# The k products of a channel mix in three F32R products, and three steps of the step loop reordered, in a fused attention and channel-mix kernel

## The chip, the cores and the metric

The kernel runs on one core of one Trainium2 chip. The metric is the device time of one execution in microseconds (us); lower is better. The kernel before took 117.43 us, the median of three runs (117.34 to 117.43). TensorE (PE), VectorE (DVE), ScalarE (ACT), GpSimd (POOL) and SyncE (SP, which issues DMAs here) each run their own list of instructions in order, and wait for each other by semaphores.

## The reference

For each of 8 batches of 512 tokens with 128 features, a layer norm with modulation, self-attention with f as query, key and value, a gated residual, a second modulated layer norm, and a channel mix that looks one token back. Cut to what matters:

```python
mod = (silu(c) @ wmod).reshape(8, 6, 1, 128)          # sa, ca, ga, sb, cb, gb
h = layernorm(x) * (1 + ca) + sa
f = h @ W + b
e = f @ f.T + clip(|i - j|, 0, 10) * 0.01              # 512 x 512 a batch
x = x + ga * (softmax(e) @ f)
h = layernorm(x) * (1 + cb) + sb
x_prev = h shifted by one token, zeros in front
xr = mu_r * h + (1 - mu_r) * x_prev
xk = mu_k * h + (1 - mu_k) * x_prev
r = sigmoid(xr @ W_r.T);  k = xk @ W_k.T
x = x + gb * (r * (square(relu(k)) @ W_v.T))
```

## The kernel before

The batches go through a software pipeline. A loop of steps t = -1 to 7 is written out once for each engine, by hand and in the order in which that engine is to work; no scheduler moves anything. In step t the attention of batch t runs, beside it the first part of batch t + 1 (norm, projection), and the channel mix of batches t - 1 and t - 2. `is_mixed(b)` is true for batches 0 to 6; batch 7, `LAST`, has its own code in halves after the loop, and step 7 its own order on TensorE (`last_step`).

On TensorE a middle step has this order, with the names that the profile shows:

- the scores of batch t into four banks E (L853, L858, L859): F32 numbers are split into a high part, `fT_hi`, and a low part, `fT_lo`, both of type F32R, and three F32R products, high by high, low by high, high by low, are summed. ScalarE makes `fT_hi`, GpSimd the rest `fT_lo` (L329);
- four transposes each: `xn` of the next batch (pv<-ident,xn, called xnT), `fT` (bank_a<-ident,fT, called ftok), and the normalised second input `xn2` of batch t - 1 (bank_c<-ident,xn, called h2T, function `h2T_of`);
- one transpose of the negated row maxima (L893, called nmx), for which VectorE must have finished the four maxima of the scores and split them;
- v of batch t - 2 (pv<-wv_g,kaT), the shift of the scores by their maxima (L904), the projection of batch t + 1 (L790), and softmax times f (L918, called pv);
- k of batch t - 1 (L776, `k_of`), one F32 product of 512 columns, then r of the same batch (bank_c<-ffn_wT,xrT, `r_of`), which writes the bank C that h2T wrote before it.

A F32 product shows in the trace as two MATMUL records, an F32R product as one. Bank C is freed for the next h2T by ScalarE's tanh of r (L372).

ScalarE's order in a middle step: modulation of hT (L348), two activations for u of the previous token (L405), four exponentials (L357), fT (L352) and fT_hi (L353), four normalisations of xn (L342), relu and square for k (L362, L365), two normalisations of xn2, the tanh, two more of xn2. Its instructions overlap a little: one starts before the one ahead ends.

GpSimd's order: the gated W_v (L302), the reciprocal deviations of batch t + 2 (L258 to L263), the sum for the output, ys (L306, `add_mix`), fT_lo (L329), and twice the reciprocal deviations and shifts for xn2 of batch t, one chain of four small instructions for each half (ve L258, nm L259, rstd L261, sh L263); the normalisations of xn2 on ScalarE wait for these. In the end, for batch 7, VectorE does that normalisation (L513), and waits for GpSimd's L250 and L252.

VectorE has the maxima (L583), nmx (L641, L643), ftok (L589), nmx_row (L652), batch statistics (L487, L493), xkT and xrT (L523, L528), gv (L537), and the residual with its statistics (L675 to L493).

Of the kernel before, what the change touches and what calls it, by code (L numbers as in the profile page):

```python
# [5 lines left out]
ALU = mybir.AluOpType  # L6
# [6 lines left out]
P = 128  # L13
# [8 lines left out]
def adaln_attention_channelmix_kernel(  # L22
# [26 lines left out]
    with ExitStack() as ctx:  # L49
        def sb(name, shape, dt=F32):  # L50
            return ctx.enter_context(nc.sbuf_tensor(name, shape, dt))
# [4 lines left out]
        def sem(name):  # L56
# [59 lines left out]
        u = sb("u", [P, B, 2, S + 1])  # L116
        xkT = sb("xkT", [P, S])
        xrT = sb("xrT", [P, S])
        krT = sb("krT", [P, S])
# [37 lines left out]
            sem(n) for n in ("dve_st2", "dve_mv2", "dve_last_xn2", "pool_ve2", "pool_rstd2", "pool_sh2"))  # L157
        pe_h2T_for_r = sem("pe_h2T_for_r")
        act_xn2, pe_h2T, act_u, dve_xk, dve_xr, pool_one_less, pool_mix = (
            sem(n) for n in ("act_xn2", "pe_h2T", "act_u", "dve_xk", "dve_xr", "pool_one_less", "pool_mix"))  # L160
# [77 lines left out]
        def _(pool):  # L238
# [70 lines left out]
            pool.wait_ge(dve_const, 1)  # L309
            rstd1_of(0)  # L310
            for t in STEPS:
                if t == 0:
                    mix_columns()
                if is_mixed(t - 2):
                    gated_wv(t - 2)
                if t + 2 < B:
                    if t + 2 == 1:
                        pool.wait_ge(dve_xn0, 2)
                    at_least(pool, act_xn, t + 1)
                    rstd1_of(t + 2)  # L320
                if t == LAST:
                    gated_wv(LAST - 1)
                if is_mixed(t - 2):
                    add_mix(t - 2)
                if 0 < t + 1 < B:

                    pool.wait_ge(act_fT_hi, t + 3)
                    pool.wait_ge(pe_scores, NT * (t + 1))
                    pool.tensor_tensor(fT_lo[:], fT[:], fT_hi[:].bitcast(F32), ALU.subtract).then_inc(pool_fT_lo, 1)  # L329
                if 0 <= t:  # L330
                    rstd2_of(t)
# [4 lines left out]
        def _(act):  # L336
# [71 lines left out]
            for t in STEPS:  # L408
                if t == 0:
                    act.wait_ge(pe_gate0, 1)  # L410
                    act.copy(gates[:, 0].rearrange("p g d -> p (g d)"), O[0][:, 2 * D:4 * D]).then_inc(act_gate0, 1)

                if 0 < t + 1 < B:
                    act.wait_ge(pe_xnT, t + 3)
                    act.wait_ge(pe_fT, t + 2)
                    modulate(hT[:], O[1][:], t + 1, 0, act_hT)
# [12 lines left out]
                if t == 1:  # L429

                    act.wait_ge(dve_xk, 1)
                    previous_token(0, slice(0, S), C[:], 0, range(1, 2))
                if 0 < t + 1 < B:
                    act.wait_ge(pe_fT, t + 3)
                    act.wait_ge(pe_ftok, t + 1)
                    if t == 0:
                        act.wait_ge(dve_fT_lo0, 2)
                    at_least(act, pool_fT_lo, t)
                    f_parts(fT[:], fT_hi[:], A[:])
# [4 lines left out]
                if t == 0:  # L444
                    act.wait_ge(pe_wT, 1)
                    act.copy(ffn_wT[:], C[:, 0:3 * P].rearrange("p (n d) -> p n d", n=3)).then_inc(act_wT, 1)
                if is_mixed(t - 1):
                    squared_relu(t - 1, slice(0, S), k_bank(t - 1)[:])
                if 0 <= t < LAST:
                    at_least(act, pe_h2T, t)  # L450
                    act.wait_ge(pool_sh2, 2 * t + 1)
                    normalize(xn2, t, blocks(0), rstd2, sh2, act_xn2)
                if is_mixed(t - 1):
                    tanh(t - 1, slice(0, S), C[:])
# [15 lines left out]
        def _(dve):  # L470
# [46 lines left out]
            def mixed_tokens(n, b, cols, src):  # L517

                if n == 0:
                    dve.wait_ge(pool_mix, 6)  # L520
                dve.wait_ge(act_u, 2 * (n + 1) if n > 0 else 1)
                at_least(dve, pe_k, min(n, LAST))
                dve.scalar_tensor_tensor(xkT[:, cols], src, now[:, 0, b:b + 1], u[:, b, 0, cols], ALU.mult,  # L523
                                         ALU.add).then_inc(dve_xk, 1)
# [185 lines left out]
        def _(pe):  # L710
# [61 lines left out]
            def k_of(b):  # L772
                pe.wait_ge(dve_xk, b + 1)
                if b + 2 < B:
                    pe.wait_ge(act_fT_hi, b + 4)
                pe.matmul(k_bank(b)[:], wkT, xkT[:], start=True, stop=True).then_inc(pe_k, 1)  # L776

# [69 lines left out]
            for t in STEPS:  # L847
# [12 lines left out]
                if t == LAST:  # L860
                    last_step()
                    continue
                if 0 < t:
                    pe.wait_ge(act_xn, t + 1)
                    pe.wait_ge(dve_x1, NT * t)
                    each_block(range(NT), lambda j: O[1][:, blk(j)], lambda j: xn[:, j], ident[:], pe_xnT, True)
# [15 lines left out]
                if t == 0:  # L882
# [4 lines left out]
                    each_block(range(3), lambda n: C[:, blk(n)], lambda n: ffn_w[:, n], ident[:], pe_wT, True)  # L887
                if is_mixed(t - 1) and t > 1:
                    h2T_of(t - 1)
                if 0 < t:  # L890
                    pe.wait_ge(dve_x1, NT * t)
                    pe.wait_ge(dve_nmx, t + 1)
                    pe.transpose(O[0][:, 0:P].bitcast(F32R), nmx[:], ident_r[:]).then_inc(pe_nmx, 1)  # L893
                if t == 1:
                    h2T_of(0)
                if is_mixed(t - 2):
# [25 lines left out]
                if is_mixed(t - 1):  # L922
                    k_of(t - 1)
                    r_of(t - 1)

# [56 lines left out]
```

## Time and profile before

| | before |
|---|---|
| median of the runs | 117.43 us |
| the profiled execution, whole | 117.49 us |
| its span, first to last instruction | 115.7 us |
| TensorE busy | 108.8 us, 94% |
| VectorE, ScalarE, GpSimd busy | 90.2, 85.0, 56.9 us |
| granted TensorE clock | 1.0 in all slices |
| DMA, mean over the span | 51 GB/s |
| chain that ended last | PE 87%, DVE 5%, issue 2%, ACT 2%, POOL 1% |

The profiled execution is 0.06 us above the median; 1.79 us of it lie outside the span. Busy shares are averages over the whole span. The chain that ended last is followed back from the last instruction: at each step to what released it, or to the instruction before it on its engine. Where it stays on one engine for long, that engine sets the pace there. A step of the loop shows in it as one period of TensorE's list.

### The profile page before, as it was taken

The numbers are of one execution on the slowest core, as the hardware profiler recorded it, in microseconds if no ns is written. First come the engines' busy times: TensorE is split into PE (matmuls) and PEld (weight loads), VectorE is DVE, ScalarE is ACT, GpSimd is POOL, SyncE is SP. The second block draws the span as 40 slices with busy tenths as digits, with TensorE's granted clock in tenths as the row PEclk, the third lists the DMA queues.
The fourth block names the chain that finished last, engine by engine and source line by source line (L and its number), as shares of the span: only waits on it lengthen the run. The fifth ranks groups of instructions, "written<-read, shape, count | busy, mean of one in ns | idle before, by whom it ended". The sixth has DMA issues, their size and how long they took to land.

```text
span 115.7 us, 2294 instructions
## 1 busy us (share of the span) xinstructions
PE 108.8 (94%) x695; PEld 87.9 (76%) x695; DVE 90.2 (78%) x331; ACT 85.0 (73%) x171; POOL 56.9 (49%) x128
## 2 busy tenths in 40 slices
PE   4999999998999999999999999999999999899980
PEld 4655669884978598878888788869786988787960
DVE  4786983889569977797969966997598578978672
ACT  3456579658997897889797888789778747843870
POOL 5514068721684098507970598139830684143340
PEclk9999999999999999999999999999999999999999
DMA  3860189500000003000300020000300030011006
GB/s 81 252 167 0 35 306 311 130 0 0 3 0 0 0 8 91 0 3 0 91 6 0 0 67 23 0 0 6 90 3 0 0 99 0 0 55 35 0 0 181
DMA packets 9963, 5.91 MB, mean 51 GB/s; under 512 B 848, under 2 KB 9696, under 8 KB 9952
## 3 DMA queue, kind: packets, MB, share of 16 engines
q1 hardware_dynamic: 9792, 5.65, 17.1%
q10 hardware_dynamic: 160, 0.14, 0.4%
q8 instruction: 5, 0.08, 0.3%
q14 instruction: 6, 0.05, 0.2%
HBM read 3.68 MB, written 2.11 MB: 50 GB/s over the span
## 4 chain that ended last, share of the span: by engine, by line
PE 87%; DVE 5%; issue 2%; ACT 2%; POOL 1%; POOLq 0%; DVEq 0%
PE pv L918 22%; PE scores L858 7%; PE scores L853 7%; PE bank_a L790 6%; PE scores L859 6%; PE pv L727 6%; PE bank_c L727 5%; PE bank_a L776 4%; PE bank_a L725 3%; PE pv L725 3%; PE bank_c L725 2%; PE bank_a L826 2%; PE scores L904 2%; PE bank_c L720 2%; PE pv L826 2%
## 5 line engine op out<-in xcount | busy, mean ns | idle before, releaser
L918 PEld LDWEIGHTS pv<-ftok,pT 128*128 128x128 f32 x224 | 26.0, 191 | 3.8 <-issue 3.7
L918 PE MATMUL pv<-ftok,pT 128*128 128x129 f32 x224 | 26.5, 276 | 0.0
L583 DVE CUSTOM_DVE_ANT_0 scores<-scores,bias 128x512 f32<-128x512 f32 x32 | 21.3, 715 | 6.6 <-PE scores L859 6.6
L342 ACT ACTIVATE xn<-xs,sh,rstd 128x128 f32<-128x128 f32 x56 | 23.9, 498 | 2.4 <-POOL sh L263 2.2
L261 POOL TENSOR_TENSOR rstd<-ve,neg_half 128x2 f32<-128x2 f32 (+1 forms) x21 | 16.9, 805 | 1.8
L258 POOL TENSOR_SCALAR ve<-mv 128x2 f32<-128x2 f32 (+1 forms) x21 | 4.0, 192 | 26.2 <-DVE mv L493 25.2
L357 ACT ACTIVATE pT<-scores 128x512 f32<-128x512 f32 x28 | 14.5, 603 | 1.7 <-PE scores L904 1.7
L487 DVE BATCH_NORM_STATS2 st<-xs 128x6 f32<-128x128 f32 x64 | 14.8, 282 | 1.2 <-DMA xs<-in_L_attn_x_dram 0.6
L853 PE MATMUL scores<-fT_hi 128*128 128x512 f32 x32 | 13.2, 412 | 0.0
L306 POOL TENSOR_TENSOR ys<-xs,gv 128x512 f32<-128x512 f32 x7 | 8.9, 1275 | 8.2 <-DVE gv L537 8.2
L858 PE MATMUL scores<-fT_hi,fT_lo 128*128 128x512 f32 x32 | 12.6, 395 | 0.0
L859 PE MATMUL scores<-fT_lo,fT_hi 128*128 128x512 f32 x32 | 12.6, 393 | 0.0
L405 ACT ACTIVATE u<-bank_c,modT,before 128x512 f32<-128x512 f32 x14 | 10.3, 776 | 2.2 <-PE bank_c L725 1.7
L727 PEld LDWEIGHTS bank_c<-ffn_wT,xrT 128*128 128x128 f32 x56 | 7.4, 192 | 3.3 <-issue 3.3
L329 POOL TENSOR_TENSOR fT_lo<-fT,fT_hi 128x512 fp32r<-128x512 f32 x7 | 8.9, 1274 | 1.4 <-ACT fT_hi L353 1.4
L679 DVE SCALAR_TENSOR_TENSOR xs<-pv,rl,xs 128x128 f32<-128x128 f32 x30 | 9.1, 346 | 0.5
L348 ACT ACTIVATE hT<-pv,modT 128x512 f32<-128x512 f32 x7 | 5.4, 774 | 4.1 <-PE pv L725 4.1
L675 DVE RECIPROCAL rl<-pv 128x2 f32<-128x2 f32 x15 | 2.5, 168 | 7.4 <-PE pv L918 6.5
L790 PE MATMUL bank_a<-hT,wa 128*128 128x512 f32 x14 | 7.8, 640 | 0.4 <-ACT hT L348 0.2
L727 PE MATMUL pv<-wv_g,kaT 128*128 128x128 f32 x56 | 8.1, 285 | 0.0
L493 DVE BATCH_NORM_AGGREGATE mv<-st 128x2 f32<-128x6 f32 x64 | 7.9, 165 | 0.0
L362 ACT ACTIVATE krT<-bank_a 128x512 f32<-128x512 f32 x6 | 3.6, 598 | 5.7 <-PE bank_a L776 5.7
(132 smaller groups left out, 211.1 us busy)
## 6 DMA issues: line engine op xcount, KB each, us to landing
xs<-in_L_attn_x_dram SPq DMA_DIRECT2D x7, 256.0 KB, 5.8
out_dram<-ys SPq DMA_DIRECT2D x7, 256.0 KB, 2.3
gates<-gate_dram SPq DMA_DIRECT2D x1, 896.0 KB, 4.9
xs<-in_L_attn_x_dram SPq DMA_DIRECT2D x2, 128.0 KB, 2.6
wm<-in_L_wmod_dram SPq DMA_DIRECT2D x1, 256.0 KB, 3.1
out_dram<-ys SPq DMA_DIRECT2D x2, 128.0 KB, 2.1
wm<-in_L_wmod_dram ACTq DMA_DIRECT2D x1, 128.0 KB, 2.9
wa<-in_L_attn_W_dram SPq DMA_DIRECT2D x1, 64.0 KB, 2.7
```

The costliest lines, as they stand in the source:

```text
L261: pool.tensor_tensor(rs[:, js], ve[:, js], neg_half[:, js], ALU.pow).then_inc(s_rstd, 1)
L342: ins = act.activation(dst[:, j], xs[:, b, j], ACT.Identity, scale=rs[:, j:j + 1], bias=sh[:, j:j + 1])
L357: act.activation(pT[:, i], E[i][:], ACT.Exp).then_inc(act_exp, 1)
L405: act.activation(u[:, b, m, cols.start + 1:cols.stop + 1], src, ACT.Identity, scale=before[:, m, b:b + 1], bias=modT[:, b, 2:3]).then_inc( ...
L487: dve.bn_stats(st[:, j], xs[:, b, j]).then_inc(s_st, 1)
L583: dve.tensor_tensor_reduce(E[i][:], E[i][:], bias[:, (NT - 1 - i) * P:(NT - 1 - i) * P + S], 1.0, LOWEST, ALU.add, ALU.max, mx[:, i:i + 1] ...
L727: mm = pe.matmul(dst(j), lhsT(j), rhs, start=True, stop=True)
L790: pe.matmul(A[:], wa[:], hT[:], start=True, stop=True).then_inc(pe_fT, 1)
L853: pe.matmul(E[i][:], fT_hi[:, blk(i)], fT_hi[:], start=True, stop=False)
L858: pe.matmul(E[i][:], fT_lo[:, blk(i)], fT_hi[:], start=False, stop=False)
L859: pe.matmul(E[i][:], fT_hi[:, blk(i)], fT_lo[:], start=False, stop=True).then_inc(pe_scores, 1)
L918: mm = pe.matmul(O[h][:, j * (D + 1):(j + 1) * (D + 1)], pT[:, k, blk(2 * h + j)], ftok[:, k], start=(k == 0 and j == 0), stop=(k == NT - ...
```

## The change

k of batches 0 to 6 is no longer one F32 product. ScalarE copies `xkT` into `xkT_hi` (F32R) after the exponentials and ahead of fT; GpSimd subtracts and writes `xkT_lo` (`low_part_of_xk`), right ahead of fT_lo; TensorE sums three F32R products. The weights are split once: `wkT_hi` by ScalarE in step 0, `wkT_lo` by GpSimd in step 1. k(b) waits for `xkT_hi`, and its third product for `xkT_lo`.

r of batches 0 to 4 moves on TensorE from the end of its step to behind the scores of the next, and its tanh on ScalarE from between the two pairs of xn2 to the front of the next step, ahead of hT. r of batch 5 (in step 6) and of batch 6 (in step 7) stay where they were. h2T of batches 1 to 5 moves from ahead of the maxima's transpose to behind it, where that of batch 0 was. GpSimd's sum for the output of batches 0 to 4 moves one step later, to the front of its list there.

TensorE, from the k product of step 1 to the shift of step 2. Before (lines as in the profile):

```order
L776 MATMUL bank_a<-xkT,ffn_wT 128x512
L727 MATMUL bank_c<-ffn_wT,xrT 128x128 x4
L853 MATMUL scores<-fT_hi 128x512
...
L725 MATMUL pv<-ident,xn 128x128 x4
L725 MATMUL bank_a<-ident,fT 128x128 x4
L725 MATMUL bank_c<-ident,xn 128x128 x4
L893 MATMUL pv<-ident_r,nmx 128x128
L727 MATMUL pv<-wv_g,kaT 128x128 x4
L904 MATMUL scores<-nmx_row,ones_r 128x512 x4
```

And now:

```order
L805 MATMUL bank_a<-xkT_hi,wkT_hi 128x512
L806 MATMUL bank_a<-xkT_hi,wkT_lo 128x512
L808 MATMUL bank_a<-xkT_lo,wkT_hi 128x512
L885 MATMUL scores<-fT_hi 128x512
...
L754 MATMUL bank_c<-ffn_wT,xrT 128x128 x4
L752 MATMUL pv<-ident,xn 128x128 x4
L752 MATMUL bank_a<-ident,fT 128x128 x4
L925 MATMUL pv<-ident_r,nmx 128x128
L752 MATMUL bank_c<-ident,xn 128x128 x4
L754 MATMUL pv<-wv_g,kaT 128x128 x4
L936 MATMUL scores<-nmx_row,ones_r 128x512 x4
```

k is three products, r (bank_c<-ffn_wT,xrT) stands behind the twelve score products, and h2T (bank_c<-ident,xn) behind the transpose of the maxima.

GpSimd, from the deviations of batch 4 in step 2 to the chains for xn2. Before:

```order
L302 TENSOR_TENSOR wv_g<-ffn_wT,gates 128x128
L258 TENSOR_SCALAR ve<-mv 128x4
...
L263 TENSOR_TENSOR sh<-nm,rstd 128x4
L306 TENSOR_TENSOR ys<-xs,gv 128x512
L329 TENSOR_TENSOR fT_lo<-fT,fT_hi 128x512
L258 TENSOR_SCALAR ve<-mv 128x2
```

And now (in step 2 there is no output sum yet; from step 3 on it stands right behind wv_g):

```order
L308 TENSOR_TENSOR wv_g<-ffn_wT,gates 128x128
L264 TENSOR_SCALAR ve<-mv 128x4
...
L269 TENSOR_TENSOR sh<-nm,rstd 128x4
L320 TENSOR_TENSOR xkT_lo<-xkT,xkT_hi 128x512
L348 TENSOR_TENSOR fT_lo<-fT,fT_hi 128x512
L264 TENSOR_SCALAR ve<-mv 128x2
```

xkT_lo took the place that ys had ahead of fT_lo.

ScalarE, in the same step, before and now:

```order
L342 ACTIVATE xn<-xs,sh,rstd 128x128 x2
L372 ACTIVATE th_r<-bank_c 128x512
L342 ACTIVATE xn<-xs,sh,rstd 128x128 x2
L348 ACTIVATE hT<-pv,modT 128x512
L405 ACTIVATE u<-bank_c,modT,before 128x512 x2
L357 ACTIVATE pT<-scores 128x512 x4
L352 ACTIVATE fT<-bank_a,vecs 128x512
```

```order
L361 ACTIVATE xn<-xs,sh,rstd 128x128 x4
L391 ACTIVATE th_r<-bank_c 128x512
L367 ACTIVATE hT<-pv,modT 128x512
L424 ACTIVATE u<-bank_c,modT,before 128x512 x2
L376 ACTIVATE pT<-scores 128x512 x4
L457 CAST xkT_hi<-xkT 128x512
L371 ACTIVATE fT<-bank_a,vecs 128x512
```

The tanh (th_r) stands behind all four xn2, and the copy to xkT_hi between the exponentials and fT.

The diff, without the declarations of tiles and semaphores:

```diff
@@ -308,11 +314,22 @@
 
             pool.wait_ge(dve_const, 1)
             rstd1_of(0)
+            def low_part_of_xk(b):
+                pool.wait_ge(act_xkT_hi, b + 1)
+                at_least(pool, pe_k, b)
+                pool.tensor_tensor(xkT_lo[:], xkT[:], xkT_hi[:].bitcast(F32), ALU.subtract).then_inc(pool_xkT_lo, 1)
+
             for t in STEPS:
                 if t == 0:
                     mix_columns()
+                if t == 1:
+                    pool.wait_ge(act_wT, 1)
+                    pool.wait_ge(act_wkT_hi, 1)
+                    pool.tensor_tensor(wkT_lo[:], wkT, wkT_hi[:].bitcast(F32), ALU.subtract).then_inc(pool_wkT_lo, 1)
                 if is_mixed(t - 2):
                     gated_wv(t - 2)
+                if is_mixed(t - 3):
+                    add_mix(t - 3)
                 if t + 2 < B:
                     if t + 2 == 1:
                         pool.wait_ge(dve_xn0, 2)
@@ -320,8 +337,10 @@
                     rstd1_of(t + 2)
                 if t == LAST:
                     gated_wv(LAST - 1)
-                if is_mixed(t - 2):
-                    add_mix(t - 2)
+                if t == LAST:
+                    add_mix(LAST - 2)
+                if is_mixed(t - 1):
+                    low_part_of_xk(t - 1)
                 if 0 < t + 1 < B:
 
                     pool.wait_ge(act_fT_hi, t + 3)
@@ -410,6 +429,8 @@
                     act.wait_ge(pe_gate0, 1)
                     act.copy(gates[:, 0].rearrange("p g d -> p (g d)"), O[0][:, 2 * D:4 * D]).then_inc(act_gate0, 1)
 
+                if is_mixed(t - 2) and t < LAST:
+                    tanh(t - 2, slice(0, S), C[:])
                 if 0 < t + 1 < B:
                     act.wait_ge(pe_xnT, t + 3)
                     act.wait_ge(pe_fT, t + 2)
@@ -430,6 +451,10 @@
 
                     act.wait_ge(dve_xk, 1)
                     previous_token(0, slice(0, S), C[:], 0, range(1, 2))
+                if is_mixed(t - 1):
+                    act.wait_ge(dve_xk, t)
+                    at_least(act, pe_k, t - 1)
+                    act.copy(xkT_hi[:], xkT[:]).then_inc(act_xkT_hi, 1)
                 if 0 < t + 1 < B:
                     act.wait_ge(pe_fT, t + 3)
                     act.wait_ge(pe_ftok, t + 1)
@@ -443,6 +468,7 @@
                     normalize(xn, t + 2, range(NT), rstd1, sh1, act_xn)
                 if t == 0:
                     act.wait_ge(pe_wT, 1)
+                    act.copy(wkT_hi[:], C[:, P:2 * P]).then_inc(act_wkT_hi, 1)
                     act.copy(ffn_wT[:], C[:, 0:3 * P].rearrange("p (n d) -> p n d", n=3)).then_inc(act_wT, 1)
                 if is_mixed(t - 1):
                     squared_relu(t - 1, slice(0, S), k_bank(t - 1)[:])
@@ -450,7 +476,7 @@
                     at_least(act, pe_h2T, t)
                     act.wait_ge(pool_sh2, 2 * t + 1)
                     normalize(xn2, t, blocks(0), rstd2, sh2, act_xn2)
-                if is_mixed(t - 1):
+                if t >= LAST - 1:
                     tanh(t - 1, slice(0, S), C[:])
                 if 0 <= t < LAST:
                     act.wait_ge(pool_sh2, 2 * t + 2)
@@ -520,6 +546,7 @@
                     dve.wait_ge(pool_mix, 6)
                 dve.wait_ge(act_u, 2 * (n + 1) if n > 0 else 1)
                 at_least(dve, pe_k, min(n, LAST))
+                at_least(dve, pool_xkT_lo, min(n, LAST))
                 dve.scalar_tensor_tensor(xkT[:, cols], src, now[:, 0, b:b + 1], u[:, b, 0, cols], ALU.mult,
                                          ALU.add).then_inc(dve_xk, 1)
                 if n == 0:
@@ -770,10 +797,15 @@
                 each_block(range(NT), lambda j: C[:, blk(j)], lambda j: xn2[:, j], ident[:], pe_h2T, True)
 
             def k_of(b):
-                pe.wait_ge(dve_xk, b + 1)
+                pe.wait_ge(act_xkT_hi, b + 1)
+                if b == 0:
+                    pe.wait_ge(pool_wkT_lo, 1)
                 if b + 2 < B:
                     pe.wait_ge(act_fT_hi, b + 4)
-                pe.matmul(k_bank(b)[:], wkT, xkT[:], start=True, stop=True).then_inc(pe_k, 1)
+                pe.matmul(k_bank(b)[:], wkT_hi[:], xkT_hi[:], start=True, stop=False)
+                pe.matmul(k_bank(b)[:], wkT_lo[:], xkT_hi[:], start=False, stop=False)
+                pe.wait_ge(pool_xkT_lo, b + 1)
+                pe.matmul(k_bank(b)[:], wkT_hi[:], xkT_lo[:], start=False, stop=True).then_inc(pe_k, 1)
 
             def v_of(b):
                 pe.wait_ge(act_ka, b + 1)
@@ -860,6 +892,8 @@
                 if t == LAST:
                     last_step()
                     continue
+                if is_mixed(t - 2):
+                    r_of(t - 2)
                 if 0 < t:
                     pe.wait_ge(act_xn, t + 1)
                     pe.wait_ge(dve_x1, NT * t)
@@ -885,14 +919,12 @@
                     each_block(range(NT), lambda j: O[1][:, blk(j)], lambda j: xn[:, j], ident[:], pe_xnT, True)
                     pe.wait_ge(w_in, 80)
                     each_block(range(3), lambda n: C[:, blk(n)], lambda n: ffn_w[:, n], ident[:], pe_wT, True)
-                if is_mixed(t - 1) and t > 1:
-                    h2T_of(t - 1)
                 if 0 < t:
                     pe.wait_ge(dve_x1, NT * t)
                     pe.wait_ge(dve_nmx, t + 1)
                     pe.transpose(O[0][:, 0:P].bitcast(F32R), nmx[:], ident_r[:]).then_inc(pe_nmx, 1)
-                if t == 1:
-                    h2T_of(0)
+                if is_mixed(t - 1):
+                    h2T_of(t - 1)
                 if is_mixed(t - 2):
                     pe.wait_ge(act_hT, t + 3)
                     v_of(t - 2)
@@ -921,6 +953,7 @@
                         mm.then_inc(pe_pv, 1)
                 if is_mixed(t - 1):
                     k_of(t - 1)
+                if t == LAST - 1:
                     r_of(t - 1)
```

## Rows read from the trace of the kernel before

**Rows 1.** Stretches of one step: PE, PEld, DVE, ACT, POOL busy, then clock, DMA, GB/s

```profile
58.32:70.58 12.26, 12.19 (x83) 10.04 (x82) 10.17 (x37) 10.32 (x21) 7.06 (x16) 1.00 0.08 23
...
82.84:95.11 12.27, 12.21 (x83) 10.05 (x82) 9.23 (x29) 8.81 (x17) 5.66 (x13) 1.00 0.08 23
```

**Rows 2.** Chain that ended last, step 4: start us, us, what

```profile
61.06 0.44 PE pv L725 x4
...
62.37 0.07 issue
62.44 0.25 PE pv L893
62.69 1.00 PE pv L727 x8
...
68.83 0.86 PE bank_a L776 x2
69.69 0.89 PE bank_c L727 x8
```

**Rows 3.** Timeline, step 4, ScalarE: start us, us, instruction [idle before]

```profile
58.63 0.87 ACT L342 ACTIVATE xn<-xs,sh,rstd 128x128 f32<-128x128 f32 x2
...
59.40 0.58 ACT L372 ACTIVATE th_r<-bank_c 128x512 f32<-128x512 f32 x1
...
60.01 0.88 ACT L342 ACTIVATE xn<-xs,sh,rstd 128x128 f32<-128x128 f32 x2
...
64.21 2.06 ACT L357 ACTIVATE pT<-scores 128x512 f32<-128x512 f32 x4 [0.35 <-PE scores L904]
...
66.13 0.71 ACT L352 ACTIVATE fT<-bank_a,vecs 128x512 f32<-128x512 f32 x1
```

**Rows 4.** Timeline, step 4, GpSimd

```profile
58.46 0.19 POOL L258 TENSOR_SCALAR ve<-mv 128x2 f32<-128x2 f32 x1
...
67.75 1.27 POOL L329 TENSOR_TENSOR fT_lo<-fT,fT_hi 128x512 fp32r<-128x512 f32 x1
...
69.11 0.19 POOL L258 TENSOR_SCALAR ve<-mv 128x2 f32<-128x2 f32 x1
...
70.71 0.19 POOL L258 TENSOR_SCALAR ve<-mv 128x2 f32<-128x2 f32 x1
```

**Rows 5.** Line L329, durations: min/median/max ns, first and last start

```profile
L329 POOL TENSOR_TENSOR fT_lo<-fT,fT_hi x7: 1267/1273/1282, 19.3 to 92.0; 128x512 fp32r<-128x512 f32 x7
```

**Rows 6.** Groups by shape, ScalarE: busy us, mean ns | idle

```profile
L365 ACT ACTIVATE kaT<-krT 128x512 f32<-128x512 f32 x7 | 4.4, 632 | 0.2
```

**Rows 7.** Timeline, steps 0 and 1, ScalarE and GpSimd

```profile
22.28 0.88 ACT L342 ACTIVATE xn<-xs,sh,rstd 128x128 f32<-128x128 f32 x2 [1.15 <-POOL sh L263]
...
29.86 0.72 ACT L352 ACTIVATE fT<-bank_a,vecs 128x512 f32<-128x512 f32 x1
...
30.43 0.72 ACT L353 ACTIVATE fT_hi<-bank_a,vecs 128x512 fp32r<-128x512 f32 x1
...
31.23 1.27 POOL L329 TENSOR_TENSOR fT_lo<-fT,fT_hi 128x512 fp32r<-128x512 f32 x1 [0.96 <-ACT fT_hi L353]
```

**Rows 8.** Chain that ended last, steps 1 and 7

```profile
32.03 0.86 PE bank_a L776 x2
...
97.86 0.44 PE bank_c L725 x4
```

**Rows 9.** Timeline, step 7 and the end

```profile
96.66 0.87 ACT L342 ACTIVATE xn<-xs,sh,rstd 128x128 f32<-128x128 f32 x2
...
102.54 1.21 ACT L399 ACTIVATE pT<-scores 128x256 f32<-128x256 f32 x4 [1.24 <-PE scores L817]
...
105.01 0.19 POOL L250 TENSOR_SCALAR ve<-mv 128x2 f32<-128x2 f32 x1 [2.39 <-DVE mv L493]
...
105.29 0.71 POOL L252 TENSOR_TENSOR rstd<-ve,neg_half 128x2 f32<-128x2 f32 x1
...
106.60 0.57 DVE L513 TENSOR_SCALAR xn<-xs,mv,rstd 128x128 f32<-128x128 f32 x2
```

More of the change, by code:

```diff
@@ L117, in adaln_attention_channelmix_kernel @@
         xkT = sb("xkT", [P, S])
+        xkT_hi = sb("xkT_hi", [P, S], F32R)
+        xkT_lo = sb("xkT_lo", [P, S], F32R)
+        wkT_hi = sb("wkT_hi", [P, D], F32R)
+        wkT_lo = sb("wkT_lo", [P, D], F32R)
         xrT = sb("xrT", [P, S])
@@ L158, in adaln_attention_channelmix_kernel @@
         pe_h2T_for_r = sem("pe_h2T_for_r")
+        act_wkT_hi, pool_wkT_lo, act_xkT_hi, pool_xkT_lo = (
+            sem(n) for n in ("act_wkT_hi", "pool_wkT_lo", "act_xkT_hi", "pool_xkT_lo"))
         act_xn2, pe_h2T, act_u, dve_xk, dve_xr, pool_one_less, pool_mix = (
```

## The prediction, made blind

> **What bounds the kernel now.** I read first the chain that ended last, then the stretches of one step, then the timeline of a middle step on each engine, and last step 7 and the end. The chain shows TensorE for a whole step without a break except one piece of 0.07 us called issue, right ahead of the transpose of the maxima [rows 2]; the stretch of step 4 has TensorE busy 12.19 of 12.26 us, ScalarE 10.32, VectorE 10.17 and GpSimd 7.06 [rows 1]. So a step costs what TensorE's list costs, and each of the other engines has 2 to 5 us left in it. That is an average. What counts is whether a chain through ScalarE and GpSimd, now with two more instructions in a row on it, still closes within one step.
>
> **k in three products.** One k is 0.86 us on the chain [rows 2]. An F32R product of 512 columns is 0.23: the twelve score products take 61.06 - 58.32 = 2.74 us [rows 1, 2]. Three are 0.69, so 0.17 less for each k: 6 x 0.17 = 1.02 us for k of batches 0 to 5. k of batch 6 gains nothing; behind it TensorE waits for VectorE's last normalisation anyway [rows 9].
>
> **The maxima behind r.** In a step before, the scores end at 61.06, xnT, ftok and h2T of 0.44 each follow, and then the 0.07 of waiting. Now 0.89 of r stands in the front of them [rows 2], so the transpose of the maxima comes 0.45 us later than it did, and they are ready. Price: -0.07 in steps 2 to 6, together 0.35. The move of r in itself is worth nothing, 0.89 goes from one step to the next. So TensorE's list makes a step of 12.26 - 0.17 - 0.07 = 12.02 us. If nothing else were late, the kernel would gain 1.37 us.
>
> **What is on the path in its place.** I take the start of the scores as 0. v ends at 2.74 + 0.89 + 0.44 + 0.44 + 0.25 + 0.44 + 1.00 = 6.20; before, the first exponential began 64.21 - 63.69 = 0.52 after v's end [rows 2, 3], so now at 6.72. What follows the four exponentials starts 66.13 - 64.21 = 1.92 after it [rows 3], at 8.64, and that is now the copy to `xkT_hi`. The trace has no such copy. Nearest are a tanh of the same shape out of PSUM, 0.58 [rows 3], and a square from SBUF to SBUF, 0.63 [rows 6]; I take 0.61, and for the bounds 0.50 and 0.75. The Trainium skill, page "ScalarE: Activation LUTs", section "What ACT_TABLE_LOAD costs", gives 186 ns + 0.833 ns an element for an activation without pointer operands, which is 0.61 us here; rows 3 and 6 agree to 0.03.
>
> The copy ends at 9.25. From ScalarE's end to GpSimd's start is 31.23 - (30.43 + 0.72) = 0.08 [rows 7]. `xkT_lo` is the form of `fT_lo`, 1.27 us, with 15 ns between the shortest and the longest [rows 5]: 9.33 to 10.60. `fT_hi` is done by then, so `fT_lo` starts at 10.60. From its start to the first chain for xn2 is 69.11 - 67.75 = 1.36, to the second another 70.71 - 69.11 = 1.60 [rows 4], and from the second chain's start to the second pair of xn2 60.01 - 58.46 = 1.55 [rows 3, 4]. That pair starts at 15.11; before, it stood at 60.01 - 58.32 = 1.69 of the next step, which is 13.95. The tanh is now behind it and starts 59.40 - 58.63 = 0.77 after it, takes 0.58 [rows 3], and h2T waits for it, since bank C must be free. From ScalarE's end to h2T's end was 98.30 - 97.53 = 0.77 in step 7 [rows 8, 9]. Sum: 15.11 + 0.77 + 0.58 + 0.77 = 17.23, or 5.21 of the next step. TensorE's own list ends h2T at 5.20. The two are level. The step keeps 12.02 us if my handoffs are right, with nothing in reserve: every 0.1 us more on this round trip is 0.1 more on each step.
>
> **The start of it.** Step 1 has another order, and there the copy takes the place of fT at 29.86 [rows 7]: done 30.47, `xkT_lo` 30.55 to 31.82, `fT_lo` to 33.09. TensorE ends k at 32.03 + 0.69 = 32.72 [rows 8], goes straight on to the scores, and wants `fT_lo` at 32.95: with the 0.08 of a handoff it waits 0.22. The second xn2 pair then starts at 31.82 + 1.36 + 1.60 + 1.55 = 36.33, h2T ends at 38.45, where TensorE alone would be at 32.72 + 5.20 = 37.92. So 0.53 us are lost once, the 0.22 among them, and as later steps have no reserve they aren't made up.
>
> **The end of it.** Scores of step 6 begin at 82.84 - 0.89 (r of batch 4 is still to come) - 5 x 0.17 - 4 x 0.07 + 0.53 = 81.35. The second pair of xn2 of batch 6 starts 15.11 later, 96.46, against 96.66 [rows 9]. Step 7 has no r ahead of it, and begins with h2T, which ended 0.77 after that pair in the old run too; the gain there is 0.20 us, though TensorE itself is at 95.11 - 6 x 0.17 - 5 x 0.07 + 0.53 = 94.27, 0.84 early. The rest of the early arrival is spent waiting for xn2. Then in step 7 the exponentials of the second half let ScalarE go at 102.54 + 1.21 - 0.10 = 103.65, now 103.45; the copy ends 104.06, `xkT_lo` 104.14 to 105.41, and only then comes the reciprocal deviation of batch 7: at 105.50, where before it began at 105.01 and could have begun at 104.81. It is done 0.28 + 0.71 later, 106.49, and VectorE's normalisation follows by 106.55, against 106.60 [rows 9]. What follows is as before.
>
> **Edits at nothing.** The weights' copy and its low part: ScalarE stood 1.15 us before xn2 in step 0, GpSimd 0.96 before `fT_lo` in step 1 [rows 7]; uncovered, under half a us each, once. The output sum one step later: GpSimd has it at the front of a step, where it waited for nothing; the stores on SP go out a step later with no one behind them but the end, whose last stores don't move. hT behind the tanh: the projection wants it 1.5 us later. If that cover went, it would show as a wait of the projection.
>
> **Sum.** -1.02 - 0.35 by TensorE, +0.53 at the start, +0.64 at h2T of batch 6 (0.84 - 0.20), +0.15 at the last deviations: -0.05 us. 117.49 - 0.05 = 117.44 for the profiled execution; that one was 0.06 above the median, so 117.4.
>
> **Rivals.**
> - A, the forecast: the gain is handed back by the chain through GpSimd. 117.2 to 117.65, 117.4. Against it: it rests on a tie.
> - B, TensorE keeps the pace: the handoffs I took from rows where the engine behind was free may be longer than they need be, or the copy takes 0.50. With a round trip 0.15 shorter the start loses 0.2 instead of 0.53, xn2 of batch 6 comes 0.64 early, and the last deviations don't matter: 116.8. Its end is 117.43 - 1.37 = 116.1. For it: ScalarE and GpSimd are far from full [rows 1].
> - C, the round trip binds every step: the copy to `xkT_hi`, then the two subtractions of 1.27 back to back, then the two xn2 chains. It decides as soon as it is longer than 12.02 us. With 0.15 more, which one slower copy or two slower handoffs give, the start, steps 3, 4 and 5, xn2 of batch 6 and the last deviations pay 0.15 each: 117.4 + 0.9 = 118.3. For it: GpSimd's list orders them one behind the other with no slack; against it: the subtraction's length hardly varies [rows 5]. The Trainium skill, "GPSIMD Engine Reference", section "4.1 Engine selection", says to give a two-input elementwise operation to VectorE, GpSimd being about twice as slow, and its section "1. Specifications" has the two share their way to SBUF; the 1.27 us of rows 5 with VectorE at work beside it shows no such contention, yet `xkT_lo` falls where VectorE has other work. By that rule the result is C.
> - D, the change doesn't save on TensorE what it says: a product whose weights or moving tile differ from the scores' could take more than 0.23, or the wait in the midst of k costs. Then 6 x 0.17 is gone; as most of it is handed back anyway, 117.5 to 117.9. Against it: the scores have the same mix of tiles and the same wait.
>
> **How the numbers follow.** A 0.36, B 0.30, C 0.27, D 0.07. About 0.2%, 0.23 us, is what a measurement can tell from no change: 117.2 to 117.66. A gives 0.27 same, 0.05 faster, 0.04 slower; B is faster; C slower; D 0.03 same, 0.01 faster, 0.03 slower. Together faster 0.36, same 0.30, slower 0.34. A's own range is 117.1 to 117.75. The range takes in B at 116.8 and part of what lies beyond, and C nearly to its 118.3: 116.5 to 118.2.
>
> **What would show it.** Right: k on the chain at 0.69, no piece of issue ahead of the maxima's transpose, steps 3 to 5 of 12.0 us, a wait of some tenths of `fT_lo` or the tanh in step 2, TensorE idle 0.5 us or more ahead of h2T in step 7, and L252's rstd in step 7 starting at 105.7 or later. B is seen by no wait ahead of h2T in step 2 or 7. C by steps of 12.2 us or more with TensorE waiting for th_r ahead of bank_c<-ident,xn. D by products of over 0.23. I am wrong if TensorE waits in the middle steps for anything but the tanh, such as the exponentials or nmx_row.

## The result: slower, by an instruction that the prediction never priced

| | before | after |
|---|---|---|
| median | 117.55 us (117.34 to 117.82, 10 runs) | 120.19 us (119.89 to 121.66, 10 runs) |
| ratio, 95% interval | | 1.0253 [1.0208, 1.0298] |
| the profiled execution | 117.49 us, span 115.7 | 121.53 us, span 119.7 |
| TensorE, VectorE, ScalarE, GpSimd busy | 108.8, 90.2, 85.0, 56.9 us | 110.1, 95.7, 88.4, 66.2 us |
| chain that ended last | PE 87%, DVE 5% | PE 57%, DVE 23% |

The forecast was 117.4 with a range of 116.5 to 118.2. The time is 2.8 us above the one and 2.0 above the other's end. The profiled execution of after is one of three near 121.6 among the ten. Its scores of batch 0 start 1.4 us later than before's (10.85 for 9.41), behind a later load of x. So only its later stretches are compared below.

The page of after, part 4, the chain by engine and by line (shares of the span):

```profile
PE 57%; DVE 23%; issue 6%; POOL 5%; DMA 3%; ACT 3%; SPq 0%; DVEq 0%; POOLq 0%
PE pv L950 18%; DVE scores L610 7%; PE pv L754 6%; PE bank_a L822 5%; DVE nmx L668 4%; DMA xs<-in_L_attn_x_dram 3%; PE scores L890 3%; DVE st L513 3%; PE scores L885 3%; PE scores L891 3%; PE bank_c L752 2%; DVE xs L706 2%; PE scores L936 2
```

One small instruction of VectorE, nmx in L668, holds 4% of the span. The stretch of step 4 of after, with the columns of [rows 1]:

```profile
59.24:71.80 12.56, 12.02 (x83) 10.22 (x82) 11.20 (x39) 10.76 (x22) 8.33 (x16) 1.00 0.07 21
```

TensorE's work is the 12.02 us that the prediction gave it, but the step takes 12.56: half a microsecond of idle time where [rows 1] had 0.07. TensorE's waits of after (us in total, times, longest):

```profile
PE pv L925 <- DVE nmx L670: 2.3, 4, 0.6
...
PE bank_c L752 <- ACT xn L361: 0.4, 1, 0.4
```

It waits four times, in steps 3 to 6, for the maxima of the scores. The chain of after in step 4, which answers to [rows 2]:

```profile
62.84 0.15 DVE mx L610
62.99 0.02 issue
63.01 1.13 DVE nmx L668
64.14 0.02 issue
64.17 0.19 DVE nmx L670
64.35 0.14 issue
64.49 0.25 PE pv L925
64.74 0.50 PE bank_c L752 x4
65.24 0.89 PE pv L754 x8
...
```

And VectorE and GpSimd there, from the timeline of after:

```profile
60.26 0.70 DVE L610 CUSTOM_DVE_ANT_0 scores<-scores,bias 128x512 f32<-128x512 f32 x1
...
62.41 0.46 POOL L308 TENSOR_TENSOR wv_g<-ffn_wT,gates 128x128 f32<-128x128 f32 x1
62.83 1.27 POOL L312 TENSOR_TENSOR ys<-xs,gv 128x512 f32<-128x512 f32 x1
...
63.01 1.12 DVE L668 TENSOR_SCALAR nmx<-mx 128x16 fp32r<-128x16 f32 x1
```

The durations of L668 (min/median/max ns):

```profile
L668 DVE TENSOR_SCALAR nmx<-mx x7: 176/1122/1154, 15.3 to 88.1; 128x16 fp32r<-128x16 f32 x7
```

A multiplication of 16 numbers a partition takes 0.18 us in three of the seven steps and 1.12 to 1.15 in steps 3 to 6. Step 2, which has no sum, has 0.18 (38.16); step 4's ends at 63.01 + 1.12 = 64.13, and GpSimd's output sum `ys` ends at 62.83 + 1.27 = 64.10. The sum began 0.18 us ahead of it. In step 7, where the maxima are split in halves, the second instruction (L626) is caught in the same way: 1.19 from 100.67, the sum 100.56 to 101.83. The first one there (L624) takes 0.34 from 100.29, and GpSimd's gated W_v ends at 100.61. The theory: **these VectorE instructions are held up until the end of a GpSimd instruction of this kind that began before them; the change moved the sum to where they fall.** Rivals: the long nmx is an effect of something else in the new order, or the sum matters only by making GpSimd late.

### The profile page after: what moved, and what is told of

Same layout as the page of the kernel before. It is cut to its first block, busy times and chain, and to the rows that moved or that the text cites. A ratio compares the mean times of both kernels' runs of the same rounds, so it can differ in the third digit from the quotient of the medians.

```text
span 119.7 us, 2337 instructions
## 1 busy us (share of the span) xinstructions
PE 110.1 (92%) x702; PEld 89.4 (75%) x702; DVE 95.7 (80%) x331; ACT 88.4 (74%) x179; POOL 66.2 (55%) x136
## 4 chain that ended last, share of the span: by engine, by line
PE 57%; DVE 23%; issue 6%; POOL 5%; DMA 3%; ACT 3%; SPq 0%; DVEq 0%; POOLq 0%
PE pv L950 18%; DVE scores L610 7%; PE pv L754 6%; PE bank_a L822 5%; DVE nmx L668 4%; DMA xs<-in_L_attn_x_dram 3%; PE scores L890 3%; DVE st L513 3%; PE scores L885 3%; PE scores L891 3%; PE bank_c L752 2%; DVE xs L706 2%; PE scores L936 2%; PE bank_a L752 2%; POOL xkT_lo L320 2%
## 5 line engine op out<-in xcount | busy, mean ns | idle before, releaser
L320 POOL TENSOR_TENSOR xkT_lo<-xkT,xkT_hi 128x512 fp32r<-128x512 f32 x7 | 8.9, 1274 | 9.9 <-ACT xkT_hi L457 9.9
L885 PEld LDWEIGHTS scores<-fT_hi 128*128 128x128 f32 x32 | 6.1, 191 | 2.1 <-ACT fT_hi L406 0.8
```

The lines of the kernel that those rows point to most:

```text
L885: pe.matmul(E[i][:], fT_hi[:, blk(i)], fT_hi[:], start=True, stop=False)
```

## The experiments

Except e5 and e7, which are each one half of the change on the kernel before, and e3, every kernel starts from the changed one. Ratios are to the kernel before, run on the same chip beside it.

### e1: the sum held back until nmx is done

```diff
                 if is_mixed(t - 3):
+                    pool.wait_ge(dve_nmx, t + 1 if t < LAST else LAST + 2)
                     add_mix(t - 3)
```

> The changed kernel, but GpSimd's output sum at the front of a step waits until the step's maxima are split (nmx done). Theory 1, a collision: the first nmx instruction took 1.12 us instead of 0.18 in each step in which the output sum ran beside it; with the sum behind it, it takes 0.18 again, a step is 12.05 to 12.15 us instead of 12.57, and the kernel is at 117.2 to 117.7. Theory 2, the round trip through the copy and the two subtractions sets the step: nmx may be short again, but the step stays at 12.4 us or more, and the kernel above 119.

Measured: 118.29 us (five from 117.75 to 118.77 and one of 120.01, which the ratio leaves out), ratio 1.007 [1.0046, 1.0095], against 1.0253. That is above the 117.2 to 117.7 expected. One added wait gives back 1.8% by the ratios, 1.4% by the medians. Step 4 of e1, timeline:

```profile
61.50 0.18 DVE L669 TENSOR_SCALAR nmx<-mx 128x16 fp32r<-128x16 f32 x1
61.71 0.17 DVE L671 SCALAR_TENSOR_TENSOR nmx<-mx,nmx 128x16 fp32r<-128x16 f32 x1
61.96 1.28 POOL L312 TENSOR_TENSOR ys<-xs,gv 128x512 f32<-128x512 f32 x1 [0.64 <-DVE nmx L671]
62.47 0.69 DVE L617 TENSOR_TENSOR ftok<-bank_a,gates 128x512 f32<-128x512 f32 x1 [0.58 <-PE bank_a L753]
```

nmx is 0.18 in all seven steps. The sum now runs beside `ftok`, which reads PSUM, and that one keeps its length (0.69, and 0.68 in after, where no sum was beside it). Steps 3 to 5 are 12.13 to 12.17 us instead of 12.56 to 12.59. The rival that the sum makes GpSimd late falls: the sum is later now and the kernel faster.

### e2: the sum in two halves

```diff
-                pool.tensor_tensor(ys[:, b], xs[:, b], gv[:].rearrange("p (j d) -> p j d", j=NT),
+                for h in range(2):
+                    ins = pool.tensor_tensor(ys[:, b, 2 * h:2 * h + 2], xs[:, b, 2 * h:2 * h + 2],
...
```

> The changed kernel with the output sum as two instructions of 256 columns, about 0.65 us each, begun at the same time. Theory 1: nmx waits only for the piece that is running, so it takes 0.5 to 0.7 us instead of 1.12, a step loses about 0.1 instead of 0.5, and the kernel is at 118 to 118.8. If nmx waits until GpSimd has nothing more to do there, it stays at 1.1 and the kernel at 120. Theory 2: no difference, 120.

Measured: 119.52 us (119.34 to 119.61), ratio 1.0181 [1.0168, 1.0194]; less gain than expected. Timeline of e2, step 4:

```profile
61.05 1.42 POOL L313 TENSOR_TENSOR ys<-xs,gv 128x256 f32<-128x256 f32 x2
61.21 0.61 DVE L670 TENSOR_SCALAR nmx<-mx 128x16 fp32r<-128x16 f32 x1
61.85 0.65 DVE L672 SCALAR_TENSOR_TENSOR nmx<-mx,nmx 128x16 fp32r<-128x16 f32 x1
```

The first half holds up L670, which gets through between the halves, and the second half then holds up L672: 1.26 us together for 1.12 + 0.18 = 1.30 in one piece. So VectorE waits for the one GpSimd instruction that is running, and the two engines take turns. The second form, with two operands in SBUF, waits as the first one does.

### e3: the kernel before, with only the sum moved

```diff
+                if is_mixed(t - 3) and t < LAST:
+                    pool.wait_ge(dve_max, NT * t + 3)
+                    add_mix(t - 3)
...
-                if is_mixed(t - 2):
-                    add_mix(t - 2)
+                if t == LAST:
+                    add_mix(LAST - 3)
+                    add_mix(LAST - 2)
```

The sum of batches 0 to 3 goes one step later and is released by the third maximum, so that it falls beside nmx in steps 3 to 6 (that of batch 4 moves to step 7, where nmx stays at 0.17); there is no three-product k and no moved r.

> The kernel before, with k as one F32 product and nothing reordered on TensorE, but GpSimd's output sum one step later and let go by the third maximum of steps 3 to 6, so that it runs while VectorE splits the maxima. Theory 1: nmx takes about 0.7 us instead of 0.18 in four steps, TensorE's transpose of the maxima comes some 0.5 us late in each, and the kernel is at 119 to 119.7. Theory 2: no difference from before, 117.5.

Measured: 119.48 us (119.34 to 119.79), ratio 1.0175 [1.016, 1.019]. Timeline of e3, step 4:

```profile
62.01 1.27 POOL L306 TENSOR_TENSOR ys<-xs,gv 128x512 f32<-128x512 f32 x1 [1.11 <-DVE mx L587]
...
62.62 0.70 DVE L645 TENSOR_SCALAR nmx<-mx 128x16 fp32r<-128x16 f32 x1
```

nmx ends at 63.32, the sum at 63.28. With the rest of the kernel untouched the misplaced sum alone costs 2.1 us: steps 3 to 5 are 12.78 to 12.80 us instead of 12.26 [rows 1]. That also takes away the rival that something else in the new order makes nmx long: nothing else of it is here.

### e8: a sum of one input

```diff
-                pool.tensor_tensor(ys[:, b], xs[:, b], gv[:].rearrange("p (j d) -> p j d", j=NT),
-                                   ALU.add).then_inc(pool_y, 1)
+                pool.tensor_scalar(ys[:, b], gv[:].rearrange("p (j d) -> p j d", j=NT), 1.0, 0.0,
+                                   ALU.mult, ALU.add).then_inc(pool_y, 1)
```

It leaves x out of the sum. The question is whether GpSimd's two inputs make the conflict.

> The changed kernel with GpSimd's output sum replaced by an operation with one input, which leaves the sum with x out. If what blocks VectorE is any long GpSimd operation, nmx (L668 there) is blocked until its end, so about as long as the GpSimd operation has to run. If it takes two GpSimd inputs, nmx is 0.18 us and steps are near 12.15 us.

Measured, one execution: 117.98 us beside 117.39 for before. Timeline of e8, step 4:

```profile
60.76 0.63 POOL L312 TENSOR_SCALAR ys<-gv 128x512 f32<-128x512 f32 x1
60.90 0.52 DVE L668 TENSOR_SCALAR nmx<-mx 128x16 fp32r<-128x16 f32 x1
```

Both end at 61.4 (61.39 and 61.42). One input or two, nmx waits for the end; the shorter instruction only makes the wait shorter.

### e5 and e7: the two halves of the change, each alone

e5 is before with r behind the scores, the tanh at the front of ScalarE's step and h2T behind the maxima's transpose. k stays F32, the sum where it was.

```diff
+                if is_mixed(t - 2):
+                    r_of(t - 2)
...
-                if is_mixed(t - 1) and t > 1:
-                    h2T_of(t - 1)
...
-                if t == 1:
-                    h2T_of(0)
+                if is_mixed(t - 1):
+                    h2T_of(t - 1)
```

> The kernel before with r, its tanh and h2T moved as in the change, k as one F32 product, output sum and all else as before. TensorE's list wins only the 0.07 us ahead of the maxima's transpose, the tanh and hT stand later. Theory 1: 117.1 to 117.5, no gain or loss over 0.3. Theory 2, the reordering itself costs: over 117.8.

Measured: 116.73 us (116.64 to 117.14), ratio 0.9949 [0.9928, 0.9969]. Better than expected. The chain of e5 in step 4:

```profile
61.47 0.06 PE pv L895
61.53 0.47 PE bank_c L727 x4
62.00 1.11 PE pv L729 x8
```

These three are 1.64 us; the same three and the piece of issue were 0.44 + 0.07 + 0.25 + 1.00 = 1.76 in [rows 2]. The gap goes, and 0.05 more: a step is 12.14 us.

e7 is before with k in three products, its copy and low parts; order and sum stay.

```diff
-                pe.wait_ge(dve_xk, b + 1)
+                pe.wait_ge(act_xkT_hi, b + 1)
...
-                pe.matmul(k_bank(b)[:], wkT, xkT[:], start=True, stop=True).then_inc(pe_k, 1)
+                pe.matmul(k_bank(b)[:], wkT_hi[:], xkT_hi[:], start=True, stop=False)
+                pe.matmul(k_bank(b)[:], wkT_lo[:], xkT_hi[:], start=False, stop=False)
+                pe.wait_ge(pool_xkT_lo, b + 1)
+                pe.matmul(k_bank(b)[:], wkT_hi[:], xkT_lo[:], start=False, stop=True).then_inc(pe_k, 1)
```

> The kernel before with k in three F32R products, r, tanh and h2T and the output sum where they were. GpSimd then has three operations of 1.27 us in a row, sum, xkT_lo, fT_lo, ahead of the two chains for xn2. Theory 1, no collision with the split of the maxima here (nmx 0.18 throughout), but xn2 comes about 1.3 us later than before and TensorE waits for it ahead of h2T some tenths of a us a step: 117.5 to 118.8. Theory 2, the three products by themselves slow the kernel: about 120.

Measured: 119.29 us (118.99 to 119.43), ratio 1.0151 [1.013, 1.0173], above the expectation. The chain of e7 by engine, from its page:

```profile
POOL 31%; PE 30%; issue 18%; DVE 10%; ACT 5%; DMA 3%; SPq 0%; POOLq 0%; DVEq 0%
```

nmx is at 0.18 throughout. Part of its chain in step 4:

```profile
66.82 0.50 POOL ys L312
...
68.06 1.21 POOL xkT_lo L320
69.29 1.30 POOL fT_lo L346
```

A round trip like that of the prediction's rival C sets the pace here: deviations, the output sum, `xkT_lo`, `fT_lo`, xn2, and h2T early in the step. Steps 3 to 6 are 12.4 to 12.5 us, together some 0.7 over before. From the first product of the scores of step 7 to the end it is 22.13 us where before has 20.84: that is the larger part of the loss, and `xkT_lo` and the last deviations are on the chain there. So three products alone don't pay in the old order. With the moves h2T stands 0.89 + 0.25 us later in the step, and the sum leaves this chain; no run tells the two apart.

### e4, e6: the round trip shortened

e4 is e1 with the high part of xk written by VectorE from bank C, beside xkT, instead of by ScalarE's copy.

```diff
+                dve.scalar_tensor_tensor(xkT_hi[:, cols], src, now[:, 0, b:b + 1], u[:, b, 0, cols], ALU.mult,
+                                         ALU.add).then_inc(act_xkT_hi, 1)
...
-                    act.copy(xkT_hi[:], xkT[:]).then_inc(act_xkT_hi, 1)
```

> As e1, and the high part of xk is written by VectorE (a second multiply-add straight from bank C into F32R, 0.73 us) instead of copied by ScalarE behind the exponentials. If after e1 the round trip through copy and subtractions still ties with TensorE's list, it becomes 0.5 us shorter here: steps of 12.0 us, no wait ahead of h2T in steps 2 and 7, 116.3 to 116.8. If the tie was mine only on paper, or VectorE's extra 0.73 us binds, it equals e1 or is slower.

Measured: 117.23 us (117.12 to 118.63), ratio 0.9996 [0.9967, 1.0025]: better than e1, worse than expected. The timeline of e4, step 4, has the cause:

```profile
66.02 0.68 DVE L565 SCALAR_TENSOR_TENSOR gv<-th_r,pv 128x512 f32<-128x512 f32 x1
...
66.75 1.41 PEld L951 LDWEIGHTS pv<-ftok,pT 128*128 128x128 f32 x12 [0.19 <-DVE gv L565]
```

VectorE's added instruction of 0.74 us put gv late, and the second half of softmax times f writes the bank that gv reads: 3.91 us on the chain instead of 3.65. e6 moves gv ahead of xrT:

```diff
+                if between is not None:
+                    between()
...
-                    mixed_tokens(t - 1, t - 1, slice(0, S), C[:])
-                if is_mixed(t - 2) and t < LAST:
-                    gated_v(t - 2, slice(0, S), v_bank(t - 2)[:])
+                    mixed_tokens(t - 1, t - 1, slice(0, S), C[:],
+                                 (lambda: gated_v(t - 2, slice(0, S), v_bank(t - 2)[:])) if is_mixed(t - 2) else None)
```

> As e4, and on VectorE gv of batch t - 2 stands ahead of xrT of batch t - 1 (r is now behind the next scores and has time). In e4 each step's softmax times f took 3.91 us on the chain instead of 3.65, with a wait for gv ahead of its second half. Theory 1 (only such local waits are left, TensorE's list is 12.0 us): pv is 3.65 to 3.7 again, steps 12.0 us, 116.1 to 116.6. Theory 2 (something else holds the step at 12.2): 117.2 as e4.

Measured: **116.34 us (116.27 to 116.64), ratio 0.9909 [0.9892, 0.9925]**, faster than both kernels. The stretch of step 4 of e6, columns as in [rows 1]:

```profile
57.01:68.99 11.98, 11.98 (x83) 10.24 (x83) 10.87 (x39) 10.33 (x20) 8.32 (x16) 1.00 0.08 22
```

TensorE is busy for all of 11.98 us: it keeps the pace, as in the prediction's rival B, though in another kernel, and the step is 0.04 from the 12.02 there. e5, with k in F32, has 12.14: the three products save 0.16 us a step once nothing else is late.

### e10: the best one, with the sum let go again

```diff
-                    pool.wait_ge(dve_nmx, t + 1 if t < LAST else LAST + 2)
                     add_mix(t - 3)
```

> The same kernel of 116.34 us, with only the wait that holds GpSimd's output sum behind nmx taken away. If VectorE's nmx is held up by the sum that runs beside it, nmx takes 1.1 us again in the four steps 3 to 6, 0.9 more each, of which the pieces that TensorE still has to do beside it hide about a half: 0.4 to 0.6 a step, as in the changed kernel, so 118.0 to 118.8 us. Rival: the wait gained only by the sum's place and not by the collision: 116.3 to 116.6 us with nmx at 0.18.

Measured: 117.32 us (117.14 to 118.54), ratio 1.0006 [0.9984, 1.0027]. The collision is back and takes e6's whole gain, but at 1.0 us, not the 1.7 to 2.5 expected. Timeline of e10, step 4, and the durations of its L670:

```profile
59.93 1.29 POOL L312 TENSOR_TENSOR ys<-xs,gv 128x512 f32<-128x512 f32 x1
...
60.59 0.66 DVE L670 TENSOR_SCALAR nmx<-mx 128x16 fp32r<-128x16 f32 x1
...
L670 DVE TENSOR_SCALAR nmx<-mx x7: 176/614/660, 13.6 to 84.7; 128x16 fp32r<-128x16 f32 x7
```

Again both end together (61.22 and 61.25). But the shorter round trip lets GpSimd come to the sum earlier: 0.66 us ahead of nmx instead of 0.18. nmx waits only for what is left of it, and the pieces on TensorE hide most of that; steps 3 to 5 are 12.02 to 12.08 us. The rest, some 0.6 us, falls in step 7: L626 takes 1.04 us there and ends at 97.38, the sum at 97.36, and TensorE waits 0.3 us for the maxima. **The price of such a collision is set by how far the other instruction has come, less what the waiting engine's consumer still has to do.** The expectation had taken the price of the changed kernel, where the sum starts only 0.18 us ahead.

### e9: k of batch 6 as one F32 product

```diff
+                if b == LAST - 1:
+                    pe.wait_ge(dve_xk, b + 1)
+                    pe.matmul(k_bank(b)[:], wkT, xkT[:], start=True, stop=True).then_inc(pe_k, 1)
+                    return
```

on e6, with the high and low part of that batch left away.

> The kernel with the sum held behind nmx, the high part of xk written by VectorE and gv ahead of xrT (116.34 us), but k of batch 6 as one F32 product, with no high and low part of its xk. It leaves VectorE's high part (0.66) and GpSimd's low part (1.27) out of the last step and adds 0.86 - 0.70 = 0.16 us to TensorE there. If the last step's chain runs over VectorE's copies of xk to r's low part, 0.3 to 0.5 us goes and 0.16 comes: 116.0 to 116.2 us. Rival: TensorE sets the last step, and only the longer product counts: 116.5 us.

Measured: 116.64 us (116.29 to 117.56), ratio 0.9948 [0.9921, 0.9975]; no gain on e6 is shown. From the first product of the scores of step 7 to the end of the span it is 20.92 us, and in e6 20.90. VectorE's added copy (0.66) and GpSimd's sum (1.28) were on e6's chain there; in e9 TensorE's own work is the chain, and it is just as long.

## Why the prediction was wrong

**The step that failed** is in "Edits at nothing": "The output sum one step later: GpSimd has it at the front of a step, where it waited for nothing". It asked whether GpSimd had time for the sum, and it had. It didn't ask what else runs at that time. Behind it stands the other half of the error, in rival C: that the 1.27 us of [rows 5] "shows no such contention". They show that GpSimd isn't held up. VectorE's side was never looked at. In the trace of before nmx never ran beside a GpSimd instruction: the sum stood between the deviations and `fT_lo`, in the second half of a step, and nmx in the first. A collision that the old order avoids has no row of its own. But a like one stood at the very start of that trace:

```profile
1.42 0.88 POOL L244 IOTA offs<- 128x896 int32 x1
1.49 0.89 DVE L480 CAST ident_r<-ident 128x128 fp32r<-128x128 f32 x1 [0.19 <-POOL ident L241]
...
4.17 0.72 POOL L252 TENSOR_TENSOR rstd<-ve,neg_half 128x2 f32<-128x2 f32 x1
4.23 0.17 DVE L545 TENSOR_SCALAR silu<-silu 128x8 f32<-128x8 f32 x1
```

A VectorE copy from SBUF to SBUF of 128 numbers a partition takes 0.89 us and ends 0.08 after GpSimd's IOTA, in every trace of this case; xn of the same shape takes 0.32 to 0.35. That it was held up is likely, not shown, as no run has it alone. The second pair sets a bound: a TENSOR_SCALAR from SBUF to SBUF kept its 0.17 us inside a GpSimd instruction of 0.72 that moves only 2 numbers a partition, again in every trace. The bound for the moved sum had to be: nmx at up to 0.18 + 1.27, in steps 3 to 7.

The Trainium skill, "SBUF — State Buffer", section "Who interferes with whom", states it as a rule: VectorE and GpSimd share one pair of ports; a VectorE instruction needs it in a two-port mode, which `tensor_scalar` can enter on some operands, or with two inputs in SBUF while the GpSimd instruction reads SBUF; whoever comes second is blocked until the first one's end. The runs agree for nmx: L668 is a `tensor_scalar` (1.12 us), L672 of e2 and L626 of after have two inputs in SBUF (0.65, 1.19), each ends with GpSimd's instruction, and `ftok` with one input from PSUM isn't touched (0.69 us beside the sum). For `silu` above, also a `tensor_scalar`, a wait to the other's end did not show (0.17 us). In the prediction I had weighed the same rule as the Trainium skill's "GPSIMD Engine Reference", "1. Specifications", words it, and only against the length of GpSimd's instruction.

**How the 2.8 us add up.** A step is counted here from 0.23 us before the end of its first score product, as in [rows 1]. In after the scores of steps 3 to 7 start at 46.82, 59.41, 71.97, 84.54 and 98.01. That is 51.19 us where the prediction had 3 x 12.02 + 12.92 = 48.98: 2.21 over. Step 2 is 0.11 over (12.68 for 12.57). From the scores of step 7 to the end of the span it is 21.73 against 115.65 - 94.27 = 21.38: 0.35 more, in the step with its own collision. Together 2.67. The late start of the profiled execution (scores of step 2 at 34.14 for 32.72) makes it the 4.09 that its span is over the forecast's. Of the 2.67, e1's one wait gives back 2.1 us by the traces: 49.50 us for 51.19, and 21.32 for 21.73. By the medians, each beside its own before, it is 1.7.

**Steps that held.**
- Three products: the prediction had 0.69. The chain of after, step 6:

```profile
96.42 0.23 PE bank_a L805
96.65 0.24 PE bank_a L806
96.89 0.23 PE bank_a L808
```

  0.70 us. Rival D is out.
- TensorE's list: 12.02 busy in after, 11.98 in e6.
- The round trip. In after, step 4, and in step 7:

```profile
68.58 0.64 ACT L457 CAST xkT_hi<-xkT 128x512 fp32r<-128x512 f32 x1
...
69.29 1.27 POOL L320 TENSOR_TENSOR xkT_lo<-xkT,xkT_hi 128x512 fp32r<-128x512 f32 x1 [0.68 <-ACT xkT_hi L457]
...
70.53 1.28 POOL L348 TENSOR_TENSOR fT_lo<-fT,fT_hi 128x512 fp32r<-128x512 f32 x1
...
108.22 1.28 POOL L320 TENSOR_TENSOR xkT_lo<-xkT,xkT_hi 128x512 fp32r<-128x512 f32 x1 [1.61 <-ACT xkT_hi L457]
...
109.58 0.19 POOL L256 TENSOR_SCALAR ve<-mv 128x2 f32<-128x2 f32 x1
```

  The copy is 0.64 for 0.61, the handoff 69.29 - 69.22 = 0.07 for 0.08, the low part 1.27, and the last deviations wait behind `xkT_lo` as said. (The estimate in the prediction from the Trainium skill, "ScalarE: Activation LUTs", section "What ACT_TABLE_LOAD costs", was 0.61 as well; the trace has 0.03 more.) `fT_lo` of step 2 is waited for 0.17 (predicted 0.22), h2T of step 7 for xn 0.39 in after and 0.35 in e1 (predicted 0.5 or more).

**A term that was too small.** The forecast let the tie at h2T cost nothing. In e1, where the collision is gone, h2T is a piece of 0.60 us ahead of v where e6 has 0.47: it waits for the tanh behind xn2, which ends at 62.31. From the end of one h2T to the end of the next it is 12.13 us in e1; the prediction's numbers give 17.23 - 5.20 = 12.03, and TensorE's list alone takes 11.98 (e6). Most of the 0.10 is v, which lies on this round trip: 1.10 us in e1, where [rows 2] had 1.00 behind a wait. From the scores of step 3 (45.74) to those of step 7 (95.24) it is 49.50 us for 48.98: 0.5 over. With 0.1 in step 2 and a start some 0.3 later that is e1's 118.29 against 117.4. So without the collision the case would have been C, near its 118.3. The forecast did give slower 0.34, but for the round trip and the products, none of it for the sum.

The 0.77 from ScalarE's end to h2T's end was read in [rows 8, 9] where h2T waited for TensorE's own scores (to 97.86), not for ScalarE. In e1 it is 63.09 - 62.31 = 0.78: the figure was right by luck.

**What stays open.** Why the load of x came later in the profiled execution, and whether the same sets the other two near 121.6 apart. Which further forms of VectorE's instructions wait for GpSimd, and for which of its instructions: only those named were seen. And by what means the one holds up the other: the runs show the equal ends and that moving the sum takes the wait away or brings it back.

## What to carry to other kernels

When an instruction is moved on VectorE or GpSimd, look at what the other engine does at the new time, not only whether its own engine is free there. A short VectorE instruction with all its operands in SBUF, on a critical chain, is in danger beside a long GpSimd one over a whole tile. A minimum, median and maximum far apart for one instruction of one shape is the sign of it, and an end at the same moment as another engine's is the next thing to look for; moving one of the two is the test. If the GpSimd instruction has slack, have it wait for the critical one; cutting it in two helped little here (e2).

## What the runs showed of the hardware

- VectorE's TENSOR_SCALAR from SBUF to SBUF on 128x16 numbers took 0.18 us alone, and up to 1.15 beside a GpSimd instruction of 1.27; SCALAR_TENSOR_TENSOR on 128x8 with both inputs in SBUF 0.17 alone and up to 1.19. They wait for the rest of the running instruction (0.52 us in all beside one of 0.63 with one input, 0.61 and 0.65 with the halves), while GpSimd's instruction keeps its 1.27 to 1.29.
- VectorE's instructions with an input from PSUM kept their length beside it (ftok 0.69 us). From SBUF to SBUF isn't enough for the wait either: `silu` above kept its 0.17, and the batch statistics kept theirs while `xkT_lo` or `fT_lo` ran around them (one from 70.68 to 70.95 in after, inside `fT_lo` from 70.53 to 71.81):

```profile
L513 DVE BATCH_NORM_STATS2 st<-xs x64: 274/277/296, 2.9 to 110.1; 128x6 f32<-128x128 f32 x64
```

- A ScalarE copy of 128x512 from SBUF with conversion to F32R took 0.64 us, and a k of 512 columns 0.70 us as three F32R products where one F32 product took 0.86 [rows 2].
